# Final feed-forward of a two-layer block: another order of the tiles' steps on TensorE, ScalarE and VectorE

**Trace summary.** How to read it: one execution, slowest core, us unless ns; L and a number is a source line. 1 busy time by engine, 2 the same in 40 slices (tenths; PEclk the granted TensorE clock), 3 DMA queues, 4 the chain that set the end, 5 groups by cost and what they waited for, 6 DMA issues and landing times.

```text
span 641.4 us, 7070 instructions
## 1 busy us (share of the span) xinstructions
PE 561.4 (88%) x1762; PEld 258.6 (40%) x1762; DVE 482.1 (75%) x627; ACT 334.0 (52%) x542; POOL 338.5 (53%) x330
## 2 busy tenths in 40 slices
PE   0008999999999979989999999999999877999996
PEld 0003444444445424434444444444444333444443
DVE  5897997997975768998899999621211178999983
ACT  5264654745632143556565533244651379898872
POOL 5876575774842757666778775611204843433200
PEclk9999999999999989999999999999999979999999
DMA  6547367255300654375658975996413954775753
GB/s 234 167 139 250 121 224 246 99 185 209 125 23 34 225 183 131 103 208 166 190 157 249 296 237 145 283 324 213 126 61 66 171 100 90 128 136 129 158 108 114
DMA packets 85669, 105.14 MB, mean 164 GB/s; under 512 B 44608, under 2 KB 56512, under 8 KB 82176
## 3 DMA queue, kind: packets, MB, share of 16 engines
q1 hardware_dynamic: 59440, 67.98, 34.7%
q0 software_dynamic: 9488, 24.39, 16.0%
q10 hardware_dynamic: 16704, 12.33, 6.5%
HBM read 72.43 MB, written 22.54 MB: 148 GB/s over the span
## 4 chain that ended last, share of the span: by engine, by line
PE 63%; DVE 11%; issue 9%; POOL 9%; ACT 5%; DMA 2%; ACTq 1%; POOLq 0%; DVEq 0%
PE bank L1066 21%; PE bank L1108 11%; PE bank L1176 8%; PE bank L1142 7%; PE bank L1050 4%; PE bank L985 4%; DVE both L1230 3%; PE bank L1033 3%; PE bank L964 3%; POOL both L580 2%; DVE fwd L1209 2%; POOL src L568 2%; POOL slot_rows L619 2%; DVE fwd L1212 1%; POOL both L585 1%
## 5 line engine op out<-in xcount | busy, mean ns | idle before, releaser
L1066 PE MATMUL bank<-wexp,work 128*128 x368 | 167.4, 599 | 4.6 <-issue 4.6
L1230 DVE RECIPROCAL both<-both 128x512 f32<-128x512 f32 x32 | 107.1, 3348 | 7.9 <-POOL both L580 7.9
L1066 PEld LDWEIGHTS bank<-wexp,work 128*128 128x128 f32 x368 | 68.9, 192 | 84.2 <-issue 84.2
L568 POOL TENSOR_TENSOR src<-src,kT 128x512 f32<-128x512 f32 x32 | 41.3, 1289 | 92.2 <-ACT src L706 83.4
L1108 PE MATMUL bank<-wexp,work 128*128 x184 | 82.7, 593 | 0.0
L1256 DVE SCALAR_TENSOR_TENSOR work<-work,bank 128x512 f32<-128x512 f32 x39 | 26.5, 680 | 66.7 <-ACT work L725 66.5
L1142 PE MATMUL bank<-region,wexp 128*128 128x512 bf16 x256 | 60.4, 388 | 5.2 <-ACT wexp L899 4.1
L1033 PE MATMUL bank<-region,wexp 128*128 128x512 f32 x128 | 60.1, 614 | 0.0
L1176 PE MATMUL bank<-region,wexp 128*128 128x512 bf16 x256 | 57.9, 379 | 1.6 <-DVE wexp L1424 1.6
L1050 PE MATMUL bank<-region,wexp 128*128 128x512 f32 x128 | 57.6, 593 | 0.0
L725 ACT ACTIVATE work<-bank 128x512 f32<-128x512 f32 x39 | 23.1, 592 | 59.1 <-PE bank L1066 31.3
(11 more groups left out here) (160 smaller groups left out, 969.7 us busy)
## 6 DMA issues: line engine op xcount, KB each, us to landing
wexp<-in_expert_w_dram SPq DMA_DIRECT2D x24, 1024.0 KB, 6.0
slot_rows<-work SPq DMA_DIRECT2D x24, 256.0 KB, 4.0
work<-slot_rows ACTq DMA_DIRECT2D x92, 64.0 KB, 3.7
slot_out<-work ACTq DMA_DIRECT2D x23, 256.0 KB, 4.4
kT<-in_ft_dram SPq DMA_DIRECT2D x19, 256.0 KB, 2.6
tx<-in_xt_dram SPq DMA_DIRECT2D x16, 256.0 KB, 2.8
work<-in_w1t_dram SPq DMA_DIRECT2D x16, 256.0 KB, 3.1
work<-in_w2t_dram SPq DMA_DIRECT2D x16, 256.0 KB, 3.9
```

The costliest lines, as they stand in the source:

```text
L568: g.tensor_tensor(out=src[:, 1], in0=src[:, 0], in1=kT[:, n % 3], op=ALU.mult).then_inc(s_pre, 1)
L1066: last = mm(ps[:, :], xeT[:, s % 2, k, :], wexp[:, bass.ds(at + (m_ * KC + k) * F, F)], start=k == 0, stop=k == KC - 1)
L1230: v_.reciprocal(h_den, h_den).then_inc(s_rec, 1)
```

**Old kernel.**

| What | Before |
|---|---|
| median of 3 runs | 642.1 us (639.55 to 642.96) |
| the profiled execution | 643.17 us, span 641.4 us |
| TensorE busy over the span | 561.4 us (88%), mean granted clock 0.986 |
| VectorE / ScalarE / GpSimd busy | 75% / 52% / 53% |
| first `hidden` matmul of the last stage | at 516.88 us |
| TensorE without a gap in the chain of waits | from 537.58 to 619.8 us: `hidden` of a tile 3.45, `result` of a tile 3.45 |
| `scale_of`'s last reciprocal (L1409), start | 526.21, 532.94, 539.66, ... 573.36, 580.09, ... 606.67, ... 625.72 |
| `scale_1`: L1383, L1384, L1385, L1386, mean | 0.67, 0.15, 0.16, 0.21 us |
| `largest` (L1400), `round_2` (L1416), `finish` (L1424), mean | 1.21, 0.69, 0.75 us |
| `gelu` (L899), `scale_2` (L905), `scaled_1` (L912), mean | 0.68, 1.24, 0.81 us |
| L1406, a 128x1 VectorE operation | 0.53 to 0.6 us in the first tiles of the stage, 0.16 from 606 us on |
| last `result` matmuls | 634.46 to 638.1 us |

**Reference program.**

```python
def bitlinear(x, w):
    rms = rsqrt(maximum(mean(w * w), EPS))
    w_quant = clip(round(w * rms), -1.0, 1.0) / rms
    scale = 127.0 / maximum(max(abs(x), axis=-1, keepdims=True), EPS)
    x_quant = clip(round(x * scale), -128.0, 127.0) / scale
    return einsum('bsd,fd->bsf', x_quant, w_quant)

def L1_ffn(x, w1, w2):              # x [4, 512, 512], w1 [2048, 512], w2 [512, 2048]
    return bitlinear(gelu(bitlinear(x, w1), approximate=False), w2)

x = x + L0_ffn(L0_cond(x))          # scan, then 8 routed experts and a shared one
x = x + L1_ffn(L1_cond(x))
```

**Modification.** On TensorE, `result(t - 3)` runs after `hidden(t, 1)` instead of after `hidden(t, 3)`; for the last tile, `hidden(15, 2)` and `hidden(15, 3)` run between the halves of `result(12)`. On ScalarE, `gelu(t, 2)` goes behind `scale_2(t - 1, 1)`. On VectorE, `scale_1` leaves the head of the loop and stands, for one tile later, between `round_2(t - 1, 1)` and `largest(t, 1)`. VectorE's copy of the last tile's blocks moves from the end of turn 16 of the loop to the middle of turn 17, behind `finish(13)`. No instruction is added or removed.

```diff
--- before.py
+++ after.py
@@ -940,11 +940,10 @@
                     scale_2(t - 1, 0)
                 if t + 2 < NT:
                     scaled_1(t + 2)
-                if t < NT:
-                    gelu(t, 2)
                 if t >= 1:
                     scale_2(t - 1, 1)
                 if t < NT:
+                    gelu(t, 2)
                     gelu(t, 3)
                 if t + 4 < NT:
                     tanh_1(t + 4)
@@ -1162,7 +1161,7 @@
                     pe.wait_ge(s_q2Ta, 2)
                     pe.wait_ge(s_q2Tv, 1)
 
-            def result(t):
+            def result(t, amid=None):
                 if t < NT - 1:
                     pe.wait_ge(s_q2T[t % 2], 16 * (t // 2 + 1))
                 else:
@@ -1173,20 +1172,31 @@
                 for g in range(KG):
                     if t >= NT - 2 and g == 8:
                         second_half(t)
+                    if amid and g == 8:
+                        amid()
                     last = mm(OPS[t % 2][:, :], q2T[:, t % 2, g, :], w2T[:, g, :], start=g == 0, stop=g == KG - 1)
                 last.then_inc(s_out, 1)
+
+            def rest():
+                hidden(NT - 1, 2)
+                hidden(NT - 1, 3)
 
             pe.wait_ge(s_tern, NU)
             for t in range(NT + 3):
                 if t == 0:
                     q1_tr(0)
                 if t < NT:
-                    for j in range(4):
-                        hidden(t, j)
-                        if t == 0 and j == 1:
-                            q1_tr(1)
-                if t >= 3:
+                    hidden(t, 0)
+                    hidden(t, 1)
+                if t == 0:
+                    q1_tr(1)
+                if t == NT - 1:
+                    result(t - 3, amid=rest)
+                elif t >= 3:
                     result(t - 3)
+                if t < NT - 1:
+                    hidden(t, 2)
+                    hidden(t, 3)
 
 
         @block.vector
@@ -1440,9 +1450,8 @@
             product_1(2)
             round_1(1)
             product_1(3)
+            scale_1(2)
             for t in range(NT + 4):
-                if t + 2 < NT:
-                    scale_1(t + 2)
                 if t < NT:
                     largest(t, 0)
                 if 1 <= t <= NT:
@@ -1451,16 +1460,18 @@
                     round_1(t + 2)
                 if t >= 4:
                     finish(t - 4)
-                if 1 <= t <= NT:
-                    round_2(t - 1, 1)
-                if t < NT:
-                    largest(t, 1)
-                    scale_of(t)
-                if t == NT:
+                if t == NT + 1:
                     dve.wait_ge(s_q2tr, 3)
                     dve.wait_ge(s_out, NT - 2)
                     v_.tensor_copy(q2T[:, 1, 12:16].rearrange("p g t -> p (g t)"), Q2PS[2][:, 0:512]
                                    ).then_inc(s_q2Tv, 1)
+                if 1 <= t <= NT:
+                    round_2(t - 1, 1)
+                if t + 3 < NT:
+                    scale_1(t + 3)
+                if t < NT:
+                    largest(t, 1)
+                    scale_of(t)
 
 
 _INS = ['x', 'fside_BxSxS_0', 'cond_512', 'L0_cond_w', 'L0_cond_u', 'L0_ffn_router_w', 'L0_ffn_gate_w',
```

**Estimate beforehand.** The prediction took the ring of scale_of, scale_2, gelu and largest, becoming about 6.90 us a turn, as what counts: about +2 us from the ring, -1.5 at the end, near 642.6; it predicted 643 us, range 639.5 to 655.5.

**After the run.** Change in run time: +1.9%.

The kernel after takes 653.78 us (median of 6 runs, 652.84 to 655.65) against 641.84 us (639.55 to 644.11): ratio 1.0193, 95% interval 1.017 to 1.0215. It is about 12 us slower. The profiled execution has a span of 651.6 us where it was 641.4. Counted from the last stage's first `hidden` matmul (515.03 us, before 516.88) to the start of the last `finish` (648.31, before 638.11), the stage takes 133.28 us instead of 121.23: 12.05 us more, which accounts for the whole slowdown.

A forecast was written before the change was run, and what follows sets the result against it.

The forecast's parts named there:

- likeliest case: Whole kernel: about +2 us from the ring, -1.5 at the end, near 642.6 us; within 0.5%: chance 0.50.
- What bounds the stage: Last stage: the ring of scale_of, scale_2, gelu, largest counts, 6.73 us a turn before, beside TensorE's 6.91 us a tile.
- gain at the start: TensorE, start of the last stage: result(0) fills the idle 1.8 us ahead of hidden(3, 2), about 2.5 us in all.
- The ring without a collision: VectorE runs scale_1 (1.22 us) before largest, the two-input operation is no longer stretched; the turn becomes about 6.90 us.
- the last scale: After thirteen turns of the ring: comes at about 627.7 us instead of 625.7.
- a collision in turn 0: Turn 0 of the last stage: the two-input operation meets GpSimd's second product and loses some 1.3 us.
- the operation would no longer be stretched: VectorE's two-input operation no longer stretches from 0.16 to 0.52 us until GpSimd's first product ends.
- a tie: GpSimd's second product and VectorE's two-input operation both counted at 4.33 us from scale_2's second start.
- the strongest way to the other side: GpSimd wins every turn: operation waits 1.27 us more, ring 8.03 us for twelve turns, about 655 us; slower: chance 0.36.
- The end: Kernel's end: finish(12) at 629.8 us instead of 627.79 holds result(14); earlier finish(13) takes back 1.3 us ahead of result(15).

**Why the prediction was right in its range and missed its likeliest case.**

**The main cause.** In the new order a 128x1 VectorE operation with two inputs in the on-chip memory (SBUF), the larger of a tile's two half-row maxima, starts behind the start of GpSimd's second 128x512 product (in the code an addition), by 0.01 to 0.03 us in turns 1 to 11 and by 0.17 in turn 0, and stands until that product ends: 1.25 us instead of 0.52 to 0.57 in turns 1 to 11, 1.11 instead of 0.60 in turn 0. It lies on the ring, the cycle of steps in which each turn of the loop waits for the one before, that paces ScalarE and VectorE: the row scale, ScalarE's two scaling steps, the rounding of the second half, the input scale of a later tile (`scale_1`, which the change moved there) and the search for the largest value. The ring turned in 8.00 us instead of 6.73, slower than TensorE's 6.91, and turns 0 to 12 took 14.4 us more. With that one operation written as a reduction, and nothing else changed, the kernel took 639.79 us against 653.78. With only `scale_1` put back in its old place the operation met the first product again, was let go after 0.52 us, and the kernel took 640.21 us.

The Trainium skill, "SBUF — State Buffer", section "Who interferes with whom", says that a VectorE instruction with two SBUF inputs contends with a GpSimd instruction that reads SBUF, and that a reduction never contends on this chip. Its section "Summary: rules for kernel authors" says that in such a pair the second to issue blocks fully until the first finishes. The runs agree: 1.25 us standing, ended by the product's end; 0.68 us when the product ran one gelu earlier (646.46 us for that kernel); 0.15 us for the reduction inside the product.

**What bounds the stage: right, and it decided.** The forecast read VectorE, 9.69 of 10 us busy beside a full TensorE, as the ring to count, and not TensorE. TensorE did gain at the start: `result(0)` began 19.13 us after the stage's first matmul instead of 21.56, 2.4 us earlier where 2.5 was forecast. It gave this back by waiting 3.8 us for a `finish`, until 552.68 us.

**The ring without a collision: right.** It was put at 6.90 us; with the reduction it measured 6.90. Turn 12, the first without a GpSimd product, came 6.89 us after turn 11 in the kernel after. With the reduction the last scale came 109.65 us after the stage's first matmul against 108.84 in the kernel before, 0.8 us later; the forecast had 2.0, of which some 1.3 for a collision in turn 0. In the kernel after that collision was there, and cost 0.95 us over the 0.16 that the operation takes alone.

**The step that failed: that the operation would no longer be stretched.** The likeliest case, 643 us, took it that the two-input operation would slip in between GpSimd's two products in turns 1 to 11. The forecast's own count put both at 4.33 us after the start of ScalarE's second scaling step (`scale_2`), a tie, and gave the win to VectorE without a row that said so. The trace of the kernel after has GpSimd at 4.33 and VectorE at 4.34 us in turn 7; VectorE lost by 0.01 to 0.03 us in every one of those turns, since both engines hang on the same ScalarE instruction and repeat their offsets to some 0.01 us. The case named as the strongest way to the other side, GpSimd winning each turn with a ring of 8.03 us and about 655 us, is what happened: 8.00 us and 653.8. Two of its terms do not add up as written. For GpSimd it listed 1.16, 0.57, 0.70 and 1.34 us, which make 3.77; the trace gives 1.13 for the scaling step, 1.14 for two gelus, 0.70 from the tanh's start to the first product and 1.36 from there to the second, together 4.33. And with 1.27 us more the ring would be 8.17; the operation lost 1.09 us (1.25 instead of 0.16), which gives 8.00. The chance given to slower, 0.36, was too small for a count that had no ground to prefer either side, when losing the tie costs 12 us and winning it gains next to nothing.

**The end: right.** Moving the copy of the last tile's blocks behind `finish(13)` was to take back 1.3 us; the stretch from the last scale to the last `finish` shrank from 12.39 to 10.96 us, and with `scale_1` in its old place it was 10.96 too. `finish(12)` was put at 629.8 us, 2.0 us late; it came at 639.42, because the ring in front of it had slipped.

**What stays open.** Whether the new order without the collision is a real gain. It took 639.79 us against 642.31 for the kernel before, ratio 0.9958 (0.9931 to 0.9986), but the old order with the same reduction took 640.38, ratio 0.9979 (0.9958 to 1.0001), and the intervals overlap. In the profiles the stage, from its first matmul to the start of the last `finish`, takes 121.23 us in the kernel before, 120.61 in the new order with the reduction and 120.19 in the old order with it. By these the new order gains nothing on its own, but one profile of each does not settle it.

**What to carry to other kernels.**

When two engines hang on one instruction and one of their later steps can block the other's, count both offsets from that instruction. If they come out equal, give each outcome its full price and half the chance: here the race came out the same way in all eleven turns and did not average out. A tiny instruction (here 128x1, 0.16 us alone) whose duration in the trace is several times that of its neighbours can be a wait in disguise. Ask which other engine's instruction it ends with before moving work in front of it, and look for a form that does not stand; here it was a reduction, at 0.15 us.

**What the runs showed of the hardware that was not expected.**

The time an instruction stands blocked by the other engine is booked as its own busy time. The 16 executions of the two-input operation are booked with 15.6 us busy in the kernel after (7.1 before), and those of the reduction in the same place with 2.5. VectorE's busy time over the whole span is 494.2 us with the first and 481.6 with the second, with the same 627 instructions; the list of waits has no entry for the difference. And the blocked operation added next to nothing after the product: it ended 0.01 us after it (580.90 and 580.89 us), though it takes 0.16 us when it runs alone.
